# Graph layers of a two-layer decoder: the product with the layer weights as three half-precision terms, its turned tiles split by ScalarE and VectorE

## The diff under test

The turned tiles that go into the graph product (k in MIXED) are no longer kept in float32: ScalarE writes their high part in float16 from the two PSUM banks, and VectorE writes what is left, banks less high part, in float16 (`cols_low`). The weights are split in the same way once, by GpSimd, at the start of the block. `graph_product` has three float16 matmuls in place of each float32 matmul. It waits for the low part, and so does the `turn_wide` that writes the same pair of banks next. The turned tiles of the output products (k in PLAIN) stay in float32, now in three buffers. `cols_low` stands at eight places in VectorE's order of a chunk.

```diff
--- before.py
+++ after.py
@@ -1379,7 +1379,11 @@
         on = r.sb("g_out", [P, GT, GHEADS, GK])
 
         cols = [z.rearrange("p (c n) -> p c n", c=GPAIRS) for z in (
-            w_qk[:, 0, :], w_qk[:, 1, :], wv[:], r.sb("g_turned", [P, GPAIRS * P])[:])]
+            w_qk[:, 0, :], w_qk[:, 1, :], wv[:])]
+
+        MIXED, PLAIN = (2, 4, 6, 7, 8, 9, 10, 12), (0, 1, 3, 5, 11, 13, 14, 15)
+        cols_hi, cols_lo = ([r.sb(f"g_cols_{n}{i}", [P, GPAIRS, P], F16) for i in range(2)] for n in ("hi", "lo"))
+        wg_hi, wg_lo = ([r.sb(f"graph_w_{n}{l}", [P, P], F16) for l in range(2)] for n in ("hi", "lo"))
         negmax = [r.sb(f"g_negmax{i}", [P, 2, 2]) for i in range(2)]
         rsum, diag = r.sb("g_rsum", [P, GT, GHEADS]), r.sb("g_diag", [P, GT, GHEADS])
         rdeg = r.sb("inv_degree", [P, GT, GHEADS])
@@ -1406,11 +1410,9 @@
         filled, drained, feat_ready, f1_lo_ready = (r.sem(n) for n in (
             "filled", "drained", "feat_ready", "f1_lo_ready"))
         y_ready, end_steps, end_steps_v = (r.sem(n) for n in ("y_ready", "end_steps", "end_steps_v"))
-
-        cols_free = [(out_done, 1, 8), (out_done, 2, 8), (filled, 2, 24), (out_done, 3, 8), (filled, 4, 24),
-                     (out_done, 4, 8), (filled, 6, 24), (filled, 8, 24), (filled, 16, 24), (filled, 20, 24),
-                     (filled, 22, 24), (out_done, 5, 8), (filled, 24, 24), (out_done, 6, 8), (out_done, 7, 8),
-                     (out_done, 8, 8)]
+        cols_lo_ready, wg_hi_ready, wg_lo_ready = (r.sem(n) for n in ("cols_lo_ready", "wg_hi_ready", "wg_lo_ready"))
+
+        FILLED = (2, 4, 6, 8, 16, 20, 22, 24)
         bank = [g.psum[:, i, :] for i in range(8)]
         two_banks = [g.psum[:, 2 * i:2 * i + 2, :] for i in range(3)]
         V_BANK = (6, 2, 3, 7, 4, 5, 6, 7)
@@ -1437,6 +1439,11 @@
             nc.gpsimd.tensor_copy(lin_bb[:], lin_b[:].broadcast_to([P, P])).then_inc(wide_ready, 1)
             nc.gpsimd.memset(ones[:], 1.0).then_inc(wide_ready, 1)
             steps.step(nc.gpsimd.memset(ident_two[:], 0.0))
+            for l in range(2):
+                nc.gpsimd.tensor_copy(wg_hi[l][:], w_g[l][:]).then_inc(wg_hi_ready, 1)
+            for l in range(2):
+                pool.wait_ge(wg_hi_ready, l + 1)
+                nc.gpsimd.tensor_tensor(wg_lo[l][:], w_g[l][:], wg_hi[l][:], ALU.subtract).then_inc(wg_lo_ready, 1)
             pool.wait_ge(w_hi_ready, 2)
             nc.gpsimd.tensor_tensor(wqk_lo[:, 1, :], w_qk[:, 1, :], wqk_hi[:, 1, :], ALU.subtract)\
                 .then_inc(w_lo_ready, 1)
@@ -1603,6 +1610,8 @@
                 j = 2 * GU // 2 * ch + k
                 if k >= 2:
                     pe.wait_ge(cols_ready, j - 1)
+                    if k - 2 in MIXED:
+                        pe.wait_ge(cols_lo_ready, 8 * ch + MIXED.index(k - 2) + 1)
                 elif k == 0:
                     pe.wait_ge(exp_ready, GU * ch + GU)
                 for c in range(GPAIRS):
@@ -1611,20 +1620,23 @@
                 ins.then_inc(wide_turned, 1)
 
             def graph_product(ch, k, l, i):
-                pe.wait_ge(cols_ready, 16 * ch + k + 1)
+                at = MIXED.index(k)
+                pe.wait_ge(cols_lo_ready, 8 * ch + at + 1)
                 fill_ring(ch, i)
                 fill_ring(ch, i + 1)
                 for h in range(2):
                     part = slice(h * GK, (h + 1) * GK)
                     nc.tensor.matmul(bank[4 + (i + h) % 3], ones[part, :], bias[l][part].rearrange("p h d -> p (h d)"),
                                      start=True, stop=False, skip_group_check=True)
+                hi, lo = cols_hi[at % 2], cols_lo[at % 2]
                 for c in range(GPAIRS):
-                    for h in range(2):
-                        part = slice(h * GK, (h + 1) * GK)
-                        ins = nc.tensor.matmul(bank[4 + (i + h) % 3][:, c * GK:(c + 1) * GK], cols[k % 4][part, c, :],
-                                               w_g[l][part, part], start=False, stop=True, skip_group_check=True)
-                        if c == GPAIRS - 1:
-                            ins.then_inc(filled, 1)
+                    for left, right in ((hi, wg_hi), (lo, wg_hi), (hi, wg_lo)):
+                        for h in range(2):
+                            part = slice(h * GK, (h + 1) * GK)
+                            ins = nc.tensor.matmul(bank[4 + (i + h) % 3][:, c * GK:(c + 1) * GK], left[part, c, :],
+                                                   right[l][part, part], start=False, stop=True, skip_group_check=True)
+                            if c == GPAIRS - 1 and right is wg_lo:
+                                ins.then_inc(filled, 1)
 
             def fill_ring(ch, ring):
                 if ring >= 3:
@@ -1638,7 +1650,7 @@
                 b, qt = t // 2, 1 - t % 2
                 at = (2 * b + qt) * D
                 for c in range(GPAIRS):
-                    ins = nc.tensor.matmul(bank[7][:, at:at + D], cols[k % 4][:, c, :], by[:, c, :],
+                    ins = nc.tensor.matmul(bank[7][:, at:at + D], cols[PLAIN.index(k) % 3][:, c, :], by[:, c, :],
                                            start=(first and c == 0), stop=(last and c == GPAIRS - 1),
                                            skip_group_check=True)
                 ins.then_inc(out_done, 1)
@@ -1751,6 +1763,7 @@
             pe.wait_ge(const_done, 2)
             pe.wait_ge(v_ones, 2)
             pe.wait_ge(bias_ready, 8)
+            pe.wait_ge(wg_lo_ready, 2)
             chunk(0)
             chunk(1)
 
@@ -1803,11 +1816,16 @@
             def copy_cols(ch, k):
                 j = 16 * ch + k
                 act.wait_ge(wide_turned, j + 1)
-                if j >= 4:
-                    free, count, of_chunk = cols_free[(k - 4) % 16]
-                    act.wait_ge(free, of_chunk * (ch if k >= 4 else ch - 1) + count)
-                nc.scalar.copy(halves(cols[k % 4].rearrange("p c n -> p (c n)")), two_banks[k % 2])\
-                    .then_inc(cols_ready, 1)
+                if k in MIXED:
+                    before = 8 * ch + MIXED.index(k) - 2
+                    if before >= 0:
+                        act.wait_ge(filled, 24 * (before // 8) + FILLED[before % 8])
+                else:
+                    before = 8 * ch + PLAIN.index(k) - 3
+                    if before >= 0:
+                        act.wait_ge(out_done, before + 1)
+                out = cols_hi[MIXED.index(k) % 2][:] if k in MIXED else cols[PLAIN.index(k) % 3]
+                nc.scalar.copy(halves(out.rearrange("p c n -> p (c n)")), two_banks[k % 2]).then_inc(cols_ready, 1)
 
             def gelu_first(ch, t):
                 act.wait_ge(drained, 24 * ch + 2 * t + 2)
@@ -1955,6 +1973,13 @@
                     nc.vector.tensor_tensor(x[:, h], x[:, h], heads(bank[4 + (i + h) % 3]), ALU.add)\
                         .then_inc(drained, 1)
 
+            def cols_low(ch, k):
+                at = MIXED.index(k) % 2
+                dve.wait_ge(cols_ready, 16 * ch + k + 1)
+                nc.vector.tensor_tensor(halves(cols_lo[at][:].rearrange("p c n -> p (c n)")), two_banks[k % 2],
+                                        halves(cols_hi[at][:].rearrange("p c n -> p (c n)")), ALU.subtract)\
+                    .then_inc(cols_lo_ready, 1)
+
             def feats_low(ch, t):
                 dve.wait_ge(feat_ready, 3 * GT * ch + 2 * t + 2)
                 nc.vector.tensor_tensor(f1_lo[:, t, :, 0:GK], f1[:, t], f1_hi[:, t, :, 0:GK], ALU.subtract)\
@@ -1993,12 +2018,16 @@
                 mix_first(ch, 0)
                 scale_difference(ch, 1)
                 mix_first(ch, 1)
+                cols_low(ch, 2)
                 scale_difference(ch, 2)
                 mix_first(ch, 2)
+                cols_low(ch, 4)
                 before_gelu(ch, 0, 0, 0)
                 scale_difference(ch, 3)
                 mix_first(ch, 3)
+                cols_low(ch, 6)
                 before_gelu(ch, 0, 1, 2)
+                cols_low(ch, 7)
                 feats_low(ch, 0)
                 before_gelu(ch, 0, 2, 4)
                 feats_low(ch, 1)
@@ -2012,14 +2041,18 @@
                 keep_feats(ch, 1)
                 take_feats(ch, 1, 10)
                 mix_second(ch, 1, 10)
+                cols_low(ch, 8)
                 keep_feats(ch, 2)
                 take_feats(ch, 2, 12)
                 mix_second(ch, 2, 12)
+                cols_low(ch, 9)
                 before_gelu(ch, 1, 0, 14)
                 keep_feats(ch, 3)
                 take_feats(ch, 3, 16)
                 mix_second(ch, 3, 16)
+                cols_low(ch, 10)
                 before_gelu(ch, 1, 1, 18)
+                cols_low(ch, 12)
                 before_gelu(ch, 1, 2, 20)
                 before_gelu(ch, 1, 3, 22)
                 if ch < LAST:
```

## What the kernel has to compute

```python
q = (xn @ Wq).reshape(b, n, HEADS, DHEAD).transpose(0, 2, 1, 3) * scale     # k, v alike
attn = softmax(where(causal_mask, mask_value, q @ k.T))
out = attn @ v
adj = clip(attn + eye(n), 0.0, 1.0)
deg = sum(adj, axis=-1)
feats = v
for l in range(2):
    h = feats @ gnn_w[l] + gnn_b[l]          # 64 x 64 weights, shared by the heads
    h = (adj @ h) / deg
    feats = gelu(h + feats, approximate=False)
gnn_out = feats @ lin_w + lin_b
return layer_norm((out + gnn_out) @ Wo, gamma_out)
```

## Baseline

| what | value |
|---|---|
| time, median of 3 runs | 946.78 us (946.58 to 946.88) |
| the profiled execution | 944.5 us, span 942.8 us |
| mean granted TensorE clock of it | 0.88 |
| PE busy (share of the span) | 689.2 us (73%) |
| DVE busy | 626.9 us (66%) |
| ACT busy | 492.2 us (52%) |
| POOL busy | 374.9 us (40%) |

### One profiled run, no edit

How to read it: one execution, slowest core, us unless ns; L and a number is a source line. 1 busy time by engine, 2 the same in 40 slices (tenths; PEclk the granted TensorE clock), 3 DMA queues, 4 the chain that set the end, 5 groups by cost and what they waited for, 6 DMA issues and landing times. The chain is left out here.

```text
span 942.8 us, 20853 instructions
## 1 busy us (share of the span) xinstructions
PE 689.2 (73%) x8356; PEld 522.5 (55%) x8356; DVE 626.9 (66%) x1310; ACT 492.2 (52%) x825; POOL 374.9 (40%) x316
## 2 busy tenths in 40 slices
PE   7994777878877532793779789798888459997352
PEld 2333455756666512462557688577888248776232
DVE  3885556666656376426769866489683568888666
ACT  5643666666665411122469553579444168886142
POOL 5794464444444352000749600278200075561000
PEclk9897899999999965597689999989899779998575
DMA  6574000000000000000000000000000000000000
GB/s 213 193 212 125 1 2 2 2 3 2 2 3 2 2 5 0 3 14 0 1 2 1 2 2 2 1 1 2 2 2 1 23 1 1 0 0 1 1 0 23
DMA packets 15987, 20.21 MB, mean 21 GB/s; under 512 B 3912, under 2 KB 12304, under 8 KB 15904
## 3 DMA queue, kind: packets, MB, share of 16 engines
q1 hardware_dynamic: 15472, 19.03, 6.4%
q10 hardware_dynamic: 432, 0.01, 0.0%
HBM read 18.44 MB, written 0.59 MB: 20 GB/s over the span
## 5 line engine op out<-in xcount | busy, mean ns | idle before, releaser
L647 POOL TENSOR_TENSOR probs_lo<-probs,probs_hi 128x768 f16<-128x768 f32 x64 | 105.0, 1641 | 108.6 <-ACT probs L837 108.6
L897 DVE TENSOR_REDUCE max_cols<-banks 128x2 f16<-128x768 f32 x64 | 61.7, 964 | 81.4 <-PE banks L729 81.4
L836 ACT ACTIVATE probs_hi<-banks 128x768 f16<-128x768 f32 x64 | 51.9, 811 | 46.9 <-PE banks L752 46.7
L771 PE MATMUL banks<-values_hi,probs_hi 128*128 128x65 f16 x384 | 41.3, 193 | 46.3 <-DVE out_normal L914 39.4
L2139 POOL TENSOR_TENSOR nq_head_part<-nq_part,head_rows 128x1024 f16<-128x1024 f16 x32 | 59.9, 1894 | 32.3 <-PE banks L2176 31.2
L771 PEld LDWEIGHTS banks<-values_hi,probs_hi 128*128 128x128 f16 x384 | 35.2, 97 | 54.8 <-issue 29.4
L2176 PE MATMUL banks<-nk_part,nq_head_part 128*128 128x256 f16 x384 | 53.7, 278 | 10.5 <-POOL nq_head_part L2139 9.5
L2252 ACT ACTIVATE n_probs<-banks,n_negmax 128x256 f32<-128x256 f32 x128 | 53.9, 475 | 13.9 <-DVE n_negmax L2300 13.3
L837 ACT ACTIVATE probs<-banks 128x768 f32<-128x768 f32 x64 | 51.5, 805 | 0.0
L2305 DVE TENSOR_TENSOR n_probs_cols_part<-banks,n_probs_cols_part 128x512 f16<-128x512 f32 x64 | 44.0, 688 | 11.0 <-ACT n_probs_cols_part L2260 11.0
L1474 POOL TENSOR_TENSOR g_diag_products<-g_probs,identity_two 128x512 f32<-128x512 f32 x32 | 40.7, 1270 | 21.0 <-ACT g_probs L1788 13.0
(11 more groups left out here) (486 smaller groups left out, 2351.3 us busy)
## 6 DMA issues: line engine op xcount, KB each, us to landing
c_wide<-ssm_c_rows SPq DMA_DIRECT2D x8, 512.0 KB, 3.8
abs_z<-ssm_c_rows SPq DMA_DIRECT2D x4, 512.0 KB, 4.4
soft_tail<-ssm_c_rows SPq DMA_DIRECT2D x4, 512.0 KB, 4.4
x_rows<-in_x_dram SPq DMA_DIRECT2D x1, 512.0 KB, 4.5
ctx_rows<-in_ctx_dram SPq DMA_DIRECT2D x1, 512.0 KB, 5.4
mk_rows<-in_L_xattn_mk_dram SPq DMA_DIRECT2D x1, 512.0 KB, 5.9
xattn_w<-in_L_xattn_wq_w_dram SPq DMA_DIRECT2D x1, 512.0 KB, 6.5
xattn_w<-in_L_xattn_wk_w_dram SPq DMA_DIRECT2D x1, 512.0 KB, 7.3
```

The costliest lines, as they stand in the source:

```text
L647: nc.gpsimd.tensor_tensor(flat(e_lo[n % 3][:]), flat(e[n % 2][:]), flat(e_hi[n % 3][:]), ALU.subtract)\
L771: ins = nc.tensor.matmul(o_bank[:, at:at + VW], probs[n % 3][:, h, keys], vals[:, tile, 2 * c + h, :], start=(kt == 0 and i == 0), stop=(k ...
L836: nc.scalar.activation(e_hi[n % 3][:], banks_of(("unit", n))[:, :, 0:KEYS], ACT.Exp, scale=DK ** -0.5)
L897: nc.vector.tensor_reduce(max_col[n % 2][:].rearrange("p (h n) -> p h n", h=2)[:, :, 0], row_banks[:, :, 0:KEYS], AX.X, ALU.max, negate=Tr ...
```

## Expected

TensorE bounds the second layer, a ScalarE-VectorE chain the first. Per chunk, third addition 4.2 us later, 0.6 us gap absorbed, 2.0 us given back less 0.9 of waits: net 2.5 us, 5 for both; 952 us, range 947 to 957.5.

## Timing with the edit

New time over old: 1.0075, so slower.

| kernel | median | lowest to highest |
|---|---|---|
| before | 946.78 us (5 runs) | 946.58 to 947.47 us |
| after | 953.54 us (5 runs) | 952.10 to 956.28 us |

The changed kernel is slower: the ratio is 1.0075, with a 95% interval of 1.0054 to 1.0096, which is 7.1 us (5.1 to 9.1 us). The profiled execution of after is the slowest of its five (956.28 us, span 954.6 us).

What follows compares the result with a forecast made beforehand.

Steps and rivals of the forecast that it cites:

- The chain in the first layer: First layer, ScalarE and VectorE: copy's end to third addition sums to 14.9 us less about 0.9 of overlaps.
- Where the chain starts: First layer: second mixed tile's copy ends 0.3 us earlier; third addition starts at about 560.8, not 556.6, 4.2 us later.
- The cost of a subtraction: VectorE: 16 subtractions from PSUM of about 1.3 us each, judged by the pair of 128x512 additions.
- The time of a product: TensorE, graph layers: 48 half-precision matmuls at about 27 ns take about 1.4 us, not 1.9; 8 us saved in all.
- the way to a faster kernel: Matmuls overlap, product 0.7 us, second layer saves 4.8 us per chunk, chain 1 us shorter: about 944 us; faster, chance 0.13.
- What the second layer gives back: Second layer: four faster products give back 2.0 us per chunk, of which waits take about 0.9.
- 0.9 us of waits: Second layer: waits for the later ring releases take about 0.9 of the 2.0 us given back per chunk.
- a gap behind the third addition: Behind the first layer's third addition: a gap of some 0.6 us is absorbed.
- what TensorE saves counts: Second layer: TensorE runs nearly without a gap, so its savings count; four products give back 2.0 us.

## Review

### Why the prediction was right, and where its steps missed

The prediction said 952 us, slower by 5.2 us; measured were 953.5 us, slower by 6.8 us by the medians and by 7.1 us by the ratio. The main cause of the loss is the order of VectorE's work in the first graph layer: a subtraction that makes a low part stands ahead of an addition that was ready to run, and waits for a copy that ScalarE makes later. With only those three additions moved ahead of their subtractions, and all 16 subtractions kept, the kernel took 0.9986 of the time before (0.9972 to 1.0000), where the change as it was took 1.0075. The second cause, as far as the runs show it, is VectorE's load in the second layer, which ate what the faster products gave there.

Below, the stretch is the part of a chunk from the first scaling of the mixed tiles to the sum that ends the graph layers, and the third addition is the one of the third tile's product in the first layer.

- **The chain in the first layer, right.** The prediction added up copies, subtractions, additions and gelus from the end of the second mixed tile's copy to the third addition, 14.0 us in all. It took 14.0 us in both chunks. A kernel with the change in the first layer alone was as slow as the whole change, 1.0071 (1.0048 to 1.0095), its graph stretches 3.1 and 3.0 us longer.
- **Where the chain starts, missed and partly covered by luck.** The copy was expected 0.3 us earlier than before, and so the third addition 4.2 us later. In the second chunk the copy ended 1.0 us earlier (9.4 us after the start of the stretch, before 10.4), as the product ahead of it was 1.03 us faster, and the addition came only 3.5 us later (23.38 us, before 19.89). In the first chunk the addition came 4.2 us later (24.05 us), but because the granted clock of TensorE was 0.54 over the first 2.4 us of the stretch, where it had been 1.00 before and was 1.00 in the second chunk.
- **The cost of a subtraction, right.** 1.3 us were taken from a pair of additions of the same size that read the same banks; it took 1.22 us. The Trainium skill ("VectorE: DVE Perf Modes", The TRN2 errata) gives a float32 addition of two tensors as (N + 151) / 0.96 ns; by that, 1024 elements take an estimated 1224 ns, and the trace agrees with 1.22 us, here with one operand in the banks and a half-precision result.
- **The time of a product, missed.** Half-precision matmuls of 128 columns over 64 rows had followed each other at 27 ns, and that spacing was taken for 64 columns as well. It makes 1.3 us for the 48 matmuls of a product, which was put at 1.4 us. The product took 0.79 us: a pair of matmuls, one in each half of the rows, started every 0.055 us with 128 columns and every 0.029 us with 64. TensorE thus won 1.03 us per product, not 0.5; a time of 0.7 us had been named as part of the way to a faster kernel. The Trainium skill ("TensorE: Matmul & The Clock Gate", Part 3: Packing small matmuls, The mechanism) has matmuls in different row groups of the array overlap, and a weight load run during a matmul of another row group. The trace agrees: the pair takes 0.029 us, no longer than one matmul of 128 rows and 64 columns, which started every 0.030 us in the mixing of the kernel before.
- **What the second layer gives back, missed.** The prediction counted 2.0 us of faster products less 0.9 us of waits, a gain of 1.1 us, and 0.6 us for a gap behind the third addition, of which 0.3 us came. From the third addition to the end of the chunk, the changed kernel took 42.6 and 43.0 us, before 42.8 and 42.9: nothing came back, though TensorE was busy 4.6 and 4.1 us less. With the change in the second layer alone the part took 43.4 us in both chunks, 0.5 us more than before at the same granted clock of 0.96. The term that failed is the 0.9 us, and with it the step that what TensorE saves counts because it runs there nearly without a gap. It did so before (busy for 90% of the part in the first chunk), but VectorE had hardly a gap in the front part of it either: before the change it ran from 559.6 to 574.3 us with one gap of 0.2 us, and a subtraction added there takes 1.14 us. Counted from the third addition, the second layer's additions for the tiles 0, 1 and 2 started 0.8, 1.4 and 3.5 us later than before in the first chunk, and TensorE's gain turned into waits for VectorE (among them 2.4 us, before 1.2, until the mixing's results were taken out of the banks, and 1.6 us, before none, for an addition). Moving the additions of this layer ahead of the subtractions did not help; the part took 45.1 to 45.4 us, against 43.8 to 44.1 us with the first layer's order alone.
- **The two misses nearly cancelled, which is luck.** 1.03 us per product were won and not 0.5, but the second layer let none of it through; hence the sum was only 1.5 us too small by the medians. With the measured product alone put into the prediction's own sum, the chain costs 3.5 us and the second layer gives back 4.1 less 0.9 us; less the 0.6 us of the gap, that is an estimate of 0.3 us won per chunk, no loss at all.
- **The way to a faster kernel did not come.** The prediction had named as its strongest rival that a product takes 0.7 us, the second layer saves 4.8 us per chunk and the kernel takes about 944 us. The product's time was about right and the saving failed on VectorE: without any subtraction the kernel took 0.9866 of the time before (0.9845 to 0.9886), so the faster products alone are worth 1.3%. The subtractions cost more than that: 10.2 us per chunk, 4.9 of them by their order in the first layer.

What stays open: that the second layer's loss is load rests on the added work of about 1.14 us per subtraction, which fits the length of the part with five of them and with none, and on a timeline without gaps in its front part; the order there was changed only after the first layer's, and in one way. What the granted clock adds was not measured apart. Making the low parts on another engine wasn't tried.

### What to carry to other kernels

When a split adds a step between a copy and the product, look at what stands behind that step in the order of the engine that runs it: work that is already ready must not be queued behind work that waits for a later copy. Here the addition of the third tile came 5.7 us later in one order of the subtractions than in the other, at nearly the same granted clock (0.99 and 1.00). And read the pace of a stretch from both engines: one that was idle for a third of the time on average had 15 us with hardly a gap, and work added there took back all that the other engine had won.

### What the runs showed of the hardware

Pairs of half-precision matmuls of 64 rows and 64 columns, each with its own weight load of 128 columns, followed each other every 0.03 us: 48 in 0.79 us, 16 ns each. Matmuls of 128 rows and 64 columns followed each other every 0.03 us too. The 32 float32 matmul records that the 48 replace took 1.82 us, 57 ns each. Three half-precision terms are thus 2.3 times as fast as one float32 product of this shape. TensorE's busy time fell by 6.4 and 7.1 us per stretch with them, and its granted clock, 0.97 before, was 0.93 and 0.95 over the stretches; in the kernel without subtractions it was 1.00 and 0.98. In the changed kernel TensorE waited for 5.4 us from 562.1 us on, and the granted clock was 0.50 (1.2 GHz) from 566 to 572 us and 1.00 (2.4 GHz) from 573 us on. In the second chunk it was 0.50 from 702 to 708 us, behind the same wait.
